# Embedding gathers of a recommendation MLP: rows and W1 kept in SBUF, GpSimd two landed tables ahead, the table sum formed by DVE from the gathered rows

**Profile.** One profiled execution on the slowest core, in us unless ns is written; L12 is line 12 of the kernel. 1 busy time (PEld: TensorE's weight loads), 2 busy tenths in 40 slices (PEclk: granted clock), 3 DMA queues, 4 the chain that ended last, 5 costly groups with the idle time before them and its releaser, 6 DMA issues.

```text
span 144.4 us, 1243 instructions
## 1 busy us (share of the span) xinstructions
PE 88.3 (61%) x278; PEld 46.0 (32%) x278; DVE 28.6 (20%) x75; ACT 20.4 (14%) x42; POOL 99.5 (69%) x111
## 2 busy tenths in 40 slices
PE   0768197609751792666734917906936609988881
PEld 0307142205320440231303404404502205545771
DVE  2302012202220201221211302202012202113451
ACT  0401011101110110110201101101101101122342
POOL 2577777777777777777777777776777776777400
PEclk9999999995999569977996895995599985699999
DMA  4413443462336446646345282582372571242311
GB/s 102 125 55 45 51 55 90 86 91 55 91 82 87 51 67 99 68 80 102 85 62 89 47 116 55 60 106 70 43 99 76 76 106 51 82 85 55 50 45 36
DMA packets 8756, 10.74 MB, mean 74 GB/s; under 512 B 2874, under 2 KB 7091, under 8 KB 8755
## 3 DMA queue, kind: packets, MB, share of 16 engines
q0 software_dynamic: 3328, 6.82, 33.9%
q1 hardware_dynamic: 4421, 3.73, 8.9%
q10 hardware_dynamic: 1006, 0.17, 0.7%
HBM read 10.45 MB, written 0.26 MB: 74 GB/s over the span
## 4 chain that ended last, share of the span: by engine, by line
DMA 35%; POOL 27%; PE 16%; issue 12%; POOLq 1%; DVE 0%; ACT 0%
DMA emb<-in_L_rec_tables,staged 32%; POOL emb L196 23%; PE turn L237 8%; PE first_layer L244 6%; POOL emb_tail L196 4%; DMA emb_tail<-in_L_rec_tables,row_idx 2%; DMA emb<-in_L_rec_tables,row_idx 2%; POOLq L54 1%; PE first_layer L295 1%; PE mlp L307 1%; PE scalars L317 0%; POOLq L206 0%; ACT y L487 0%; DVE h L421 0%; PE turn L285 0%
## 5 line engine op out<-in xcount | busy, mean ns | idle before, releaser
L196 POOL DMA_INDIRECT emb<-in_L_rec_tables,staged x88 | 83.2, 946 | 27.8 <-issue 23.5
L244 PE MATMUL first_layer<-emb_t,w 128*128 128x512 f32 x96 | 57.3, 731 | 0.3 <-ACT emb_t L466 0.3
L237 PE MATMUL turn<-ident,emb 128*128 128x128 f32 x96 | 20.3, 349 | 46.5 <-DMA emb<-in_L_rec_tables,staged 41.4
L237 PEld LDWEIGHTS turn<-ident,emb 128*128 128x128 f32 x96 | 14.0, 176 | 68.3 <-DMA emb<-in_L_rec_tables,staged 59.0
L466 ACT COPY emb_t<-turn 128x512 f32<-128x512 f32 x24 | 14.1, 586 | 109.0 <-PE turn L237 109.0
L244 PEld LDWEIGHTS first_layer<-emb_t,w 128*128 128x128 f32 x96 | 21.0, 241 | 17.0 <-issue 16.3
L381 DVE TENSOR_TENSOR emb_sum<-turn,emb_sum 128x512 f32<-128x512 f32 x23 | 15.9, 692 | 38.0 <-ACT emb_t L466 38.0
L369 DVE COPY staged<-row_idx 128x4 int32 (+1 forms) x22 | 4.4, 206 | 57.4 <-DMA emb<-in_L_rec_tables,staged 57.4
L196 POOL DMA_INDIRECT emb<-in_L_rec_tables,row_idx x8 | 7.7, 965 | 5.1 <-DVE row_idx L359 2.9
L196 POOL DMA_INDIRECT emb_tail<-in_L_rec_tables,row_idx x8 | 7.6, 946 | 2.4 <-issue 2.4
L295 PE MATMUL first_layer<-emb_tail_t,w_tail 128*128 128x128 f32 x32 | 4.9, 282 | 0.0
(11 more groups left out here) (33 smaller groups left out, 21.4 us busy)
## 6 DMA issues: line engine op xcount, KB each, us to landing
w<-in_L_rec_W SPq DMA_DIRECT2D x24, 128.0 KB, 2.6
emb<-in_L_rec_tables,staged POOLq DMA_INDIRECT x88, 3.6
w_tail<-in_L_rec_W SPq DMA_DIRECT2D x1, 256.0 KB, 2.9
out<-y SPq DMA_DIRECT2D x4, 64.0 KB, 1.5
w<-in_L_rec_W ACTq DMA_DIRECT2D x1, 128.0 KB
emb<-in_L_rec_tables,row_idx POOLq DMA_INDIRECT x8, 3.7
emb_tail<-in_L_rec_tables,row_idx POOLq DMA_INDIRECT x8, 3.1
cat_sb<-in_r_cat_features SPq DMA_DIRECT2D x1, 52.0 KB
```

Source lines behind the costliest of these rows:

```text
L196: nc.gpsimd.indirect_dma_start(tile, None, rows, bass.IndirectOffsetOnAxis(ap=index, axis=0)).then_inc(landed, 16)
L237: mm = nc.tensor.transpose(turn[par][:, chunk(c)], emb[:, par, c, :], ident[:, :])
L244: mm = nc.tensor.matmul(first_layer[k][:, :], w1[:, par, chunk(k)], emb_t[:, par, :], start=False, stop=False, skip_group_check=True)
```

**Starting point.**

- time, median of 3: 145.59 us (145.54 to 146.35)
- span of the profiled execution: 144.4 us
- POOL busy: 99.5 us (69%), 111 instructions
- PE busy: 88.3 us (61%)
- DVE busy: 28.6 us (20%)
- ACT busy: 20.4 us (14%)
- gathers: issue to landing, median: 3.6 us
- W1 load of one table: issue to landing, median: 2.6 us

**Task.**

```python
# numerical (512, 13), cat_features (26, 512) int32, tables (26, 6250, 128), all floats f32
emb = jax.vmap(lambda tab, idx: tab[idx])(tables, cat_features)
emb_btd = jnp.transpose(emb, (1, 0, 2))                       # (512, 26, 128)
wide_num = jax.nn.relu(numerical @ w_wide + b_wide)           # (512, 1)
cat_sum = jnp.sum(emb_btd, axis=1)                            # (512, 128)
linear_output = cat_sum + wide_num
x = jnp.concatenate([numerical, emb_btd.reshape(512, 26 * 128)], axis=1)
x = jax.nn.relu(x @ W1 + b1)                                  # W1 (3341, 256)
x = jax.nn.relu(x @ W2 + b2)                                  # W2 (256, 128)
dnn_output = x @ W3 + b3                                      # W3 (128, 1)
return jax.nn.sigmoid(dnn_output + linear_output)             # (512, 128)
```

**Patch.** All gathered rows, all of W1 and a ring of four turned tables have places of their own in SBUF; the loops are written out. W1 comes in four loads that wait for nothing. GpSimd waits, before the four gathers of a table, until the table two before has landed. The first chunk's indices of the first table are loaded by a small DMA of their own and prepared by DVE apart from the list, so the first gather does not use the turned list; the list's own load is issued by ACT's queue, and its offsets are added in one operation. DVE adds each table's gathered rows in SBUF to a sum in SBUF that is not turned, where it added from the PSUM bank. In the end the output of a chunk is put together in one bank by PE: the sum and the rows of the last two tables by way of the identity, and the third layer by a matmul with W3 spread over 128 columns; ACT's sigmoid reads that bank with the wide part as its bias, and DVE's addition of the logit is gone. The diff, cut to its core (most removed lines stand in the kernel above):

```diff
-PAIR = 2
+LATE = 2
+SLOTS = 4
+AHEAD = 2
+W1_CUTS = [0, 2, 8, 17, 26]
...
+        emb = sb("emb", [P, T, CH, D])
+        emb_t = sb("emb_t", [P, SLOTS, B])
+        late_t = sb("late_t", [P, TILES, P])
+        emb_sum = sb("emb_sum", [P, CH, D])
...
+            with nc.allow_non_contiguous_dma(reason="one index for each partition"):
+                sp.dma_start(first_cat[:, :], cat[0:1, 0:P].rearrange("a p -> p a")).then_inc(first_loaded, 16)
+            for i, loaded in enumerate(w1_loaded):
+                lo, hi = W1_CUTS[i], W1_CUTS[i + 1]
+                sp.dma_start(w1[:, lo:hi, :], W1[NUM + lo * D:NUM + hi * D, :].rearrange("(t d) n -> d t n", d=D)
+                             ).then_inc(loaded, 16)
...
-            def gather(tile, index, landed):
-                nc.gpsimd.indirect_dma_start(tile, None, rows, bass.IndirectOffsetOnAxis(ap=index, axis=0)
+            def gather(t, c, index, landed):
+                nc.gpsimd.indirect_dma_start(emb[:, t, c, :], None, rows, bass.IndirectOffsetOnAxis(ap=index, axis=0)
                                              ).then_inc(landed, 16)
...
+            def column(t, c):
+                return row_idx[:, t * CH + c:t * CH + c + 1]
+            gp.wait_ge(first_steps, 3)
+            gather(0, 0, first_row[:, :], gathered[0])
+            gp.wait_ge(rows_ready, 1)
+            for t in range(BODY):
+                if t > AHEAD:
+                    gp.wait_ge(gathered[t - AHEAD], WHOLE)
                 for c in range(CH):
...
+                    if t + c > 0:
+                        gather(t, c, column(t, c), gathered[t])
+            gp.wait_ge(gathered[BODY - AHEAD], WHOLE)
+            for c in range(CH):
+                if c == CH // 2:
+                    gp.wait_ge(gathered[BODY - AHEAD + 1], WHOLE)
+                for g in range(LATE):
+                    gather(BODY + g, c, column(BODY + g, c), late_gathered[c * LATE + g])
...
+            def turn_table(t):
+                pe.wait_ge(gathered[t], WHOLE)
+                if t >= 2:
+                    pe.wait_ge(copied, t - 1)
                 for c in range(CH):
...
+                    mm = nc.tensor.transpose(turn[t % 2][:, chunk(c)], emb[:, t, c, :], ident[:, :])
+                mm.then_inc(turned, 1)
+            def sum_table(t):
+                if t in W1_CUTS:
+                    pe.wait_ge(w1_loaded[W1_CUTS.index(t)], 16)
+                pe.wait_ge(copied, t + 1)
+                for k in range(KH):
+                    mm = nc.tensor.matmul(first_layer[k][:, :], w1[:, t, chunk(k)], emb_t[:, t % SLOTS, :],
+                                          start=False, stop=False, skip_group_check=True)
+                mm.then_inc(used, 1)
+            turn_table(0)
+            for t in range(1, BODY):
+                turn_table(t)
+                sum_table(t - 1)
+            def turn_tile(n):
+                c, g = divmod(n, LATE)
+                pe.wait_ge(late_gathered[n], 16)
+                if n < 2:
+                    pe.wait_ge(copied, BODY - 1 + n)
                 else:
...
+                    pe.wait_ge(late_copied, n - 1)
+                nc.tensor.transpose(turn[n % 2][:, 0:P], emb[:, BODY + g, c, :], ident[:, :]
+                                    ).then_inc(late_turned, 1)
+            def add_tile(n):
+                c, g = divmod(n, LATE)
+                nc.tensor.matmul(final[c % 2][:, 0:D], ident[:, :], emb[:, BODY + g, c, :],
+                                 start=False, stop=False, skip_group_check=True)
+            def sum_tile(n):
+                c, g = divmod(n, LATE)
+                pe.wait_ge(late_copied, n + 1)
                 for k, (done, ready) in enumerate([(h1_low_done, h1_low_ready), (h1_high_done, h1_high_ready)]):
                     if c >= 1 and g == 0:
                         pe.wait_ge(ready, c)
...
+                    mm = nc.tensor.matmul(first_layer[k][:, chunk(c)], w1[:, BODY + g, chunk(k)], late_t[:, n, :],
+                                          start=False, stop=False, skip_group_check=True)
+                    if g == LATE - 1:
                         mm.then_inc(done, 1)
-            def turn_sum_and_layer2(c):
-                pe.wait_ge(tail_added, (c + 1) * PAIR)
+            def add_body(c):
+                if c == 0:
+                    pe.wait_ge(added, BODY - 1)
+                    pe.wait_ge(wide_ready, 1)
+                    pe.wait_ge(vecs_ready, 1)
                 if c >= 2:
                     pe.wait_ge(y_ready, c - 1)
-                nc.tensor.transpose(mlp[c % 2][:, P:2 * P], emb_sum[:, chunk(c)], ident[:, :])
+                nc.tensor.matmul(final[c % 2][:, 0:D], ident[:, :], emb_sum[:, c, :],
+                                 start=True, stop=False, skip_group_check=True)
+            def layer2(c):
                 for k, ready in enumerate([h1_low_ready, h1_high_ready]):
                     pe.wait_ge(ready, c + 1)
                     mm = nc.tensor.matmul(mlp[c % 2][:, 0:P], w2[:, k, :], h1[:, k, chunk(c)],
...
             def layer3(c):
                 pe.wait_ge(h2_ready, c + 1)
                 if c == 0:
...
+                    pe.wait_ge(w3_ready, 1)
+                nc.tensor.matmul(final[c % 2][:, 0:D], h2[:, chunk(c)], w3_wide[:, :],
+                                 start=False, stop=True, skip_group_check=True).then_inc(final_done, 1)
+            turn_tile(0)
+            sum_table(BODY - 1)
+            for c in range(CH):
+                n = c * LATE
                 if c >= 1:
...
+                    turn_tile(n)
+                    layer2(c - 1)
+                add_body(c)
+                add_tile(n)
+                sum_tile(n)
+                turn_tile(n + 1)
                 if c >= 1:
...
+                    layer3(c - 1)
+                add_tile(n + 1)
+                sum_tile(n + 1)
+            layer2(CH - 1)
             layer3(CH - 1)
...
+            nc.vector.memset(ones[:, :], 1.0).then_inc(ones_ready, 1)
+            dve.wait_ge(first_loaded, 16)
+            nc.vector.tensor_scalar(first_lim[:, :], first_cat[:, :], float(-V), float(V - 1), ALU.max, ALU.min
+                                    ).then_inc(first_steps, 1)
             dve.wait_ge(cat_loaded, 16)
...
+            nc.vector.tensor_scalar(cat_lim[:, :], cat_sb[:, :], float(-V), float(V - 1), ALU.max, ALU.min
+                                    ).then_inc(cat_steps, 1)
+            dve.wait_ge(first_steps, 1)
+            nc.vector.tensor_scalar(first_neg[:, :], first_lim[:, :], 0.0, float(V), ALU.is_lt, ALU.mult
+                                    ).then_inc(first_steps, 1)
+            dve.wait_ge(cat_steps, 1)
+            nc.vector.tensor_scalar(cat_neg[:, :], cat_lim[:, :], 0.0, float(V), ALU.is_lt, ALU.mult
+                                    ).then_inc(cat_steps, 1)
+            dve.wait_ge(first_steps, 2)
+            nc.vector.tensor_tensor(first_row[:, :], first_neg[:, :], first_lim[:, :], ALU.add
+                                    ).then_inc(first_steps, 1)
+            dve.wait_ge(cat_steps, 2)
+            nc.vector.tensor_tensor(cat_row[:, :], cat_neg[:, :], cat_lim[:, :], ALU.add).then_inc(cat_steps, 1)
             dve.wait_ge(base_ready, 1)
             dve.wait_ge(index_turned, 1)
...
+            nc.vector.tensor_tensor(row_idx[:, :], idx_bank[:, 0:T * CH], base[:, :, :].rearrange("p t c -> p (t c)"),
+                                    ALU.add).then_inc(rows_ready, 1)
             dve.wait_ge(num_turned, 1)
             nc.vector.tensor_copy(num_t[:, :], num_bank[0:K0, :]).then_inc(num_copied, 1)
-            add_table(0, 0, first=True)
-            dve.wait_ge(scalars_done, 1)
+            dve.wait_ge(wide_done, 1)
             dve.wait_ge(small_loaded, 16 * SMALL)
-            nc.vector.tensor_scalar(wide[:, :], scalars[0][:, CH:2 * CH], 0.0, b3_sb[:, 0:1], ALU.max, ALU.add
+            nc.vector.tensor_scalar(wide[:, :], wide_bank[:, 0:CH], 0.0, b3_sb[:, 0:1], ALU.max, ALU.add
                                     ).then_inc(wide_ready, 1)
...
+            dve.wait_ge(vecs_turned, 1)
+            nc.vector.tensor_copy(vec_cols[:, :], vec_bank[:, 0:KH + 2]).then_inc(vecs_ready, 1)
+            dve.wait_ge(vecs_ready, 1)
+            dve.wait_ge(ones_ready, 2)
+            nc.vector.tensor_scalar(w3_wide[:, :], ones[:, :], w3_col, None, ALU.mult).then_inc(w3_ready, 1)
+            dve.wait_ge(gathered[0], WHOLE)
+            for t in range(1, BODY):
+                so_far = emb[:, 0, :, :] if t == 1 else emb_sum[:, :, :]
+                dve.wait_ge(gathered[t], WHOLE)
+                if t >= 2:
+                    dve.wait_ge(added, t - 1)
+                nc.vector.tensor_tensor(emb_sum[:, :, :], emb[:, t, :, :], so_far, ALU.add).then_inc(added, 1)
...
+            act.dma_start(cat_sb[:, :], cat.rearrange("t (c p) -> (t c) p", p=P)).then_inc(cat_loaded, 16)
...
+            for t in range(BODY):
+                act.wait_ge(turned, t + 1)
```

(102 more changed lines are left out.)

144 lines of the change are left out of this document (15 added, 129 removed).

**Forecast.** The prediction took POOL, issuing 104 gathers one every 1.25 us, to bound the kernel. It summed 145.6 - 1.0 (start) - 1.0 (pace) - 0.5 (tail) = 143.1 us, range 141.8 to 145.6.

**Outcome.** Slower: a run takes 1.2% more time than it did.

| | time, median | ratio to the kernel before, 95% interval | span of the profiled execution |
|---|---|---|---|
| kernel before | 145.96 us | | 144.4 us |
| changed kernel | 147.57 us | 1.0124 (1.01 to 1.0148) | 145.9 us |

The changed kernel is slower by 1.6 us. The prediction had said 143.1, and no more than 145.6.

The account below looks back on a forecast made before the run.

Parts of the forecast that it names:

- The tail: After the last landing: logit addition goes, last layer-two matmuls stop queuing, PE gets three identity matmuls a chunk; 0.5 us saved.
- The start: Before the steady gathers: first gather leaves near 3.5 us without the turned list, second near 5.0; 1.0 us saved.
- The pace: POOL's 102 gather steps from 6.07 to 134.63 us: no waits for slots with all rows kept; 1.0 us saved.
- The rival: DVE's SBUF additions hold POOL up for their length: 23 x 0.69 adds 15.9 us, giving 159; slower by over 1%: 0.10.

**Why the prediction was wrong.**

The prediction took a sum of three gains: 1.0 us at the start, 1.0 us in the pace of the gathers, 0.5 us in the tail, and got 143.1 us. The kernel took 147.57 us, 1.24% more than before. The main cause is the tail, whose term had the wrong sign: PE needs 3.01 us for a chunk of rows that comes every 2.50 us, and turns the last tile 3.0 us later after its gather than before.

**The tail (predicted -0.5 us, measured +2.4 us): the step that failed.** The prediction followed the chain behind the last landing, and there it was right: from the turning of the last tile to the end of the span, 6.24 us became 5.61 (145.9 - 140.29). But it took for granted that PE would be free when that tile lands, because the page of the kernel before shows PE idle for long stretches. It named the three added identity matmuls a chunk and did not set them against the time in which a chunk comes: two gathers, 2.50 us. PE's line for a chunk was then 22 passes of 0.11 us, 2.42 us, and about 0.6 us of waits, for ReLU behind which the second layer stood and for ACT's copy, together 3.01 us by the trace. PE fell behind by half a microsecond a chunk, 1.5 us in three chunks, and turned the last tile 6.53 us after its gather's start instead of 3.53. The other 1.5 us it was late from the first chunk on: there eight passes (0.89 us), four of them of identity matmuls, had come between the last large matmuls and the turning of the chunk's second tile, where the kernel before has none; and the half microsecond that the kernel before was late at that point too it made up within a chunk, for which the changed kernel had no room.

Two runs show the cause from both sides, by the time from the last gather's start to the end, 9.77 us before and 12.14 after. Without the identity matmuls it was 10.43 us, 1.7 less (whole kernel 145.16 us). With all of them, but with PE's operations in an order in which the waits are covered, and a third output bank, it was 10.44 us, 1.7 less (145.52 us). The whole times fell by 2.4 and 2.05 us, as these executions also had one gather held up where the changed kernel had two. And the same matmuls put into the kernel before, whose PE was busy for 1.96 of 2.59 us of a chunk, cost 0.3 us in that stretch and 0.5 us of the median (146.19 us). So neither the work nor the order alone is the cause, but their sum in one engine's line against the 2.50 us of supply.

**The start (predicted -1.0, measured -0.76 or less): right in mechanism.** The first gather no longer waits for the turned list (3.91 us for 4.66), and the second starts at 5.31 instead of 6.07. The term was a quarter too large, or nearly half, because the first gather left at 3.91 and not near 3.5: DVE began on its index only at 2.89, when it had landed, and took the list's operations in between. The second followed a full 1.40 us behind the first, as in the kernel before (6.07 - 4.66 = 1.41); the list, ready at 4.81, did not hold it. And 0.2 of the 0.76 belong to the execution of the kernel before that was profiled: with the same operations ahead of the first gather, another had its second gather at 5.86, which leaves 0.55.

**The pace (predicted -1.0, measured -0.1): wrong in size, for two reasons.** First, the waits for slots are gone, but two gathers were held up, by 0.50 and 0.40 us, by an addition of DVE that had begun 0.07 and 0.16 us before them; the prediction's sum had the addition off the path. Three other executions with all the additions had one such gather each (1.32 to 1.46 us), so their number varies. With 22 of the 23 additions left out the kernel took 146.73 us, 0.84 less, its last gather started 0.91 us earlier, and the only long gather left (1.14 us for 0.94) was the one that started within the only addition left. Second, the 1.1 us that the prediction read as the price of waits for slots was that of one execution: the kernel before with identity matmuls added in PE's tail, and POOL's part as it was, had its 102 steps in 127.47 us, the 1.25 us step. By the Trainium skill, "SBUF — State Buffer", section "Who interferes with whom", a DVE instruction with two SBUF inputs contends with a GpSimd instruction that reads SBUF, through the read interface that both share. The traces agree for these gathers, which read their indices from SBUF: beside additions with both inputs in SBUF they became longer (1.45 us for 0.95), and beside the same additions with one input in PSUM, as in the kernel before, 22 gathers at such distances kept their 0.94 to 0.95 us. Only gathers that began behind the addition, and by less than about 0.57 us, were held up.

**The rival (159 us if every addition held POOL up): right in kind, wrong in size.** An addition with both inputs in SBUF does hold a gather up, but only one that starts between about 0.04 and 0.57 us after it, and by 0.53 us at most. Two of the changed kernel's 23 additions held one up. With four additions a table twelve gathers of 104 were measurably longer, and the last one started 2.16 us later than with a single addition in the whole kernel.

**Where the rest of the gain stayed.** With the tail's waits covered, the kernel is still no faster than before (ratio 1.0007), though its start and its last chain are shorter. In that trace the last tile is still turned 4.76 us after its gather's start, 1.2 us more than before: in the first chunk it was 5.00 us, and a line of 2.45 us against 2.50 makes up only 0.05 to 0.14 us a chunk. One gather was held up by 0.38 us. And the waits for slots that the change removes cost the kernel before 1.1 us in one traced execution and next to nothing in another. The remainder, a few tenths, lies within the spread of the kernel before (144.8 to 146.5 us), and was not traced further.

**What to carry to other kernels.**

When work is moved to an engine in a stage that is fed at a fixed pace, add up that engine's line for one unit, waits between its own dependent operations included, and set it against the pace; look also at what the engine has to do when it enters the stage, for a line as long as the pace makes up nothing. "It is idle for long stretches" over the whole span says nothing of the stage. In an in-order queue, a few operations that wait for nothing belong between an operation and the one that needs its result back from another engine, and an output bank more may be what allows it (here both were changed in one run). DVE additions with both inputs in SBUF beside indirect gathers cost nothing as long as they do not begin in the half microsecond ahead of a gather's start, and up to half a microsecond each where they do; with one input in PSUM they cost the gathers nothing at any distance seen here.

**What the runs showed of the hardware that was not expected.**

An indirect gather that starts 0.04 to 0.57 us after a 128x512 f32 DVE addition with both inputs in SBUF takes longer by the rest of that stretch (0.94 us became 0.97 to 1.47), and one that starts with it or up to 0.03 us before it lengthens the addition by up to 0.07 us instead. With one input in PSUM the addition does not hold gathers up: 22 that started 0.14 to 0.56 us after such an addition took 0.94 to 0.95 us. The first gather of the kernel takes 1.10 us and the next one starts 1.40 us after it, where the others have 0.94 and 1.25, in every trace. It is not any pause that does it: a gather of the kernel before that started after 0.99 us of idle time took 0.94.
